# New slot tables for a software-pipelined audio tower on one core

**Trace summary.** One profiled execution on the slowest core, in us unless ns is written; L12 is line 12 of the kernel. 1 busy time (PEld: TensorE's weight loads), 2 busy tenths in 40 slices (PEclk: granted clock), 3 DMA queues, 4 the chain that ended last, 5 costly groups with the idle time before them and its releaser, 6 DMA issues.

```text
span 2830.7 us, 69575 instructions
## 1 busy us (share of the span) xinstructions
PE 2614.9 (92%) x26322; PEld 1895.5 (67%) x26322; DVE 2191.4 (77%) x3794; ACT 1698.9 (60%) x3390; POOL 1206.6 (43%) x2059
## 2 busy tenths in 40 slices
PE   4789999999999999999999999999999999999985
PEld 3556777766777776677777667777766777766653
DVE  2678888888888888888888888888888888887630
ACT  1345666656666665666666566666656666665543
POOL 3114334455533445553344555334455533443433
PEclk8889999999999999999999999999999999999977
DMA  2232333332233333323333332333332233222110
GB/s 71 65 77 62 93 97 80 78 87 79 71 98 97 79 79 87 79 71 98 97 79 79 86 79 72 98 97 79 80 85 79 73 98 97 75 77 73 42 44 31
DMA packets 123450, 224.01 MB, mean 79 GB/s; under 512 B 31120, under 2 KB 51152, under 8 KB 123088
## 3 DMA queue, kind: packets, MB, share of 16 engines
q1 hardware_dynamic: 123120, 219.58, 30.2%
HBM read 49.22 MB, written 31.23 MB: 28 GB/s over the span
## 4 chain that ended last, share of the span: by engine, by line
PE 68%; ACT 9%; POOL 8%; issue 6%; DVE 6%; SPq 2%; DMA 1%; POOLq 0%; DVEq 0%; ACTq 0%
PE ring L604 13%; PE product L624 12%; PE product L628 9%; PE scores L590 8%; PE ring L666 5%; PE scores L591 4%; PE ring L695 4%; POOL xf L977 3%; ACT prob L731 3%; PE ring L674 3%; PE ring L691 2%; SPq L504 2%; ACT gT L762 2%; POOL nrm L977 2%; PE ring L678 2%
## 5 line engine op out<-in xcount | busy, mean ns | idle before, releaser
L731 ACT ACTIVATE prob<-ring 128x512 f32<-128x512 f32 (+3 forms) x1600 | 872.9, 590 | 508.9 <-PE ring L604 452.4
L818 DVE MAX8 top<-scores 128x8 f32<-128x626 f32 (+1 forms) x640 | 496.5, 795 | 228.1 <-PE scores L591 227.6
L821 DVE TENSOR_REDUCE most<-scores 128x1 f32<-128x626 f32 (+1 forms) x640 | 495.3, 799 | 116.8 <-PE scores L591 115.8
L868 DVE SCALAR_TENSOR_TENSOR prob<-prob 128x1024 f32<-128x1024 f32 (+3 forms) x480 | 540.1, 1132 | 10.1 <-ACT prob L731 10.1
L624 PE MATMUL product<-prob,val 128*32 128x256 f32 (+1 forms) x7680 | 532.7, 349 | 6.8 <-DVE prob L868 3.2
L628 PE MATMUL product<-prob,ones 128*32 128x256 f32 (+1 forms) x7680 | 518.6, 341 | 0.0
L1037 POOL TENSOR_TENSOR gz<-gz,h_old 128x640 f32<-128x640 f32 x32 | 49.4, 1543 | 859.5 <-ACT gz L765 859.5
L880 DVE RECIPROCAL stage<-stage 128x128 f32<-128x128 f32 (+1 forms) x320 | 291.3, 920 | 74.7 <-ACT stage L741 74.7
L628 PEld LDWEIGHTS product<-prob,ones 128*32 128x32 f32 (+1 forms) x7680 | 243.6, 110 | 107.5 <-issue 1.1
L624 PEld LDWEIGHTS product<-prob,val 128*32 128x32 f32 (+1 forms) x7680 | 183.6, 109 | 183.5 <-issue 54.3
L910 DVE TENSOR_TENSOR lo<-full,hi 128x242 fp32r<-128x242 f32 (+1 forms) x256 | 189.5, 750 | 115.2 <-ACT full L754 103.7
(11 more groups left out here) (141 smaller groups left out, 5334.9 us busy)
## 6 DMA issues: line engine op xcount, KB each, us to landing
spill<-hx SPq DMA_DIRECT2D x32, 640.0 KB, 6.2
hxp<-spill SPq DMA_DIRECT2D x32, 640.0 KB, 5.0
stack1a<-hi SPq DMA_DIRECT2D x256, 78.2 KB, 2.1
stack1b<-hi SPq DMA_DIRECT2D x256, 78.2 KB, 2.1
stack2a<-hi SPq DMA_DIRECT2D x256, 78.2 KB, 2.1
stack2b<-hi SPq DMA_DIRECT2D x256, 78.2 KB, 2.1
expert<-experts SPq DMA_DIRECT2D x32, 514.5 KB, 3.6
h_old<-h SPq DMA_DIRECT2D x32, 320.0 KB, 3.5
```

Of the source, the lines that this page charges most:

```text
L731: act.activation(prob[0:m, plan.place_in(phase, b, BLOCKS, RING), heads[0]:heads[-1] + 1, 0:n_c], ring[0:m, n % BANKS, 0:len(heads) * n_c] ...
L818: dve.max(top[0:m, k, :], src).then_inc(scores_free, 1)
L821: dve.tensor_reduce(most[0:m, k:k + 1], src, AX.X, ALU.max, negate=True).then_inc(scores_free, 1)
L868: dve.scalar_tensor_tensor(here, here, KEPT, here, ALU.is_ge, ALU.mult).then_inc(masked, 1)
```

**Starting point.**

| quantity | value |
|---|---|
| time, median of 3 runs | 2842.52 us (2839.23 to 2850.93) |
| profiled execution: time | 2832.94 us |
| profiled execution: span | 2830.7 us |
| TensorE (PE) busy | 2614.9 us, 92% of the span |
| VectorE (DVE) busy | 2191.4 us, 77% |
| ScalarE (ACT) busy | 1698.9 us, 60% |
| GpSimd (POOL) busy | 1206.6 us, 43% |
| PE on the chain that ended last | 68% |
| DMA, mean | 79 GB/s |

**Computes.**

```python
h = einsum('bnl,lk->bnk', frames * w, Wm)              # 32 x 626 x 128
# attention part, on _layernorm(h)
Q1, K1, V1 = heads(x)                                   # 4 heads of 32
local = merge(local_attn(Q1, K1, V1, 5)) @ Wo1.T + bo1  # only the 5 largest scores of a row
Q2, K2, V2 = heads(local)
glob = merge(global_attn(Q2, K2, V2)) @ Wo2.T + bo2     # softmax over all 626
h = h + layernorm(x + glob) * gamma + beta
# network part, on _layernorm(h)
x_attn = layernorm(x) @ attn_w.T + attn_b + x
y = gelu(x_attn @ fc1_w[e].T + fc1_b[e]) @ fc2_w[e].T + fc2_b[e]
h = h + gelu(y @ next_w.T + next_b)
```

**Modification.** Every slot table has new entries; the functions that read them stay. Two entries change in more than their slot: the statistics of the front's rows (`stats_h`) go from slot 8 of X for batch +1 to slot 39 of Y for batch +2, and `next` part 0 from slot 4 of X for batch -4 to slot 31 of Y for batch -3.

```diff
@@ -80,86 +80,89 @@
 
     UNITS = {
         X: {
-            4: [("next", -4, 0)],
-            7: [("next", -4, 1)],
+            1: [("next", -4, 1)],
             9: [("turn_n", -3, 0)],
-            12: [("mix", -3, 0)],
-            13: [("q2", -1, 0)],
-            14: [("turn_n", -3, 1)],
-            15: [("k2", -1, 0)],
-            16: [("up", -3, 0)],
-            18: [("up", -3, 1), ("up", -3, 2), ("rows2", -2, 1)],
-            19: [("up", -3, 3)],
-            21: [("q2", -1, 1), ("mix", -3, 1)],
-            24: [("v1", 0, 0)],
-            25: [("k2", -1, 1)],
-            28: [("v1", 0, 1), ("up", -3, 4)],
-            33: [("up", -3, 5)],
-            35: [("turn", 1, 0)],
-            36: [("rows1", 0, 0)],
-            38: [("up", -3, 6)],
-            39: [("up", -3, 7)],
+            11: [("mix", -3, 0), ("turn_n", -3, 1)],
+            14: [("v1", 0, 0), ("q2", -1, 0)],
+            15: [("rows2", -2, 1)],
+            18: [("mix", -3, 1)],
+            19: [("k2", -1, 0)],
+            20: [("up", -3, 0), ("up", -3, 1)],
+            21: [("q2", -1, 1), ("k2", -1, 1)],
+            23: [("up", -3, 2)],
+            29: [("up", -3, 3)],
+            30: [("up", -3, 4), ("up", -3, 5)],
+            35: [("up", -3, 6)],
+            36: [("v1", 0, 1)],
+            37: [("rows1", 0, 0)],
+            38: [("up", -3, 7)],
         },
         Y: {
-            3: [("turn", 1, 1)],
-            5: [("mdct", 2, 0)],
-            7: [("mdct", 2, 1), ("rows1", 0, 1)],
-            9: [("q1", 1, 0), ("q1", 1, 1)],
+            2: [("turn", 1, 0)],
+            6: [("mdct", 2, 0)],
+            7: [("turn", 1, 1)],
+            12: [("q1", 1, 0)],
             14: [("wo2", -2, 0)],
-            16: [("wo2", -2, 1)],
-            19: [("k1", 1, 0)],
-            20: [("down", -3, 0), ("k1", 1, 1)],
-            21: [("down", -3, 1)],
-            25: [("v2", -1, 0)],
-            36: [("v2", -1, 1)],
-            38: [("rows2", -1, 0)],
+            15: [("q1", 1, 1)],
+            17: [("wo2", -2, 1)],
+            18: [("rows1", 0, 1)],
+            20: [("mdct", 2, 1)],
+            22: [("k1", 1, 0)],
+            23: [("k1", 1, 1)],
+            26: [("down", -3, 0)],
+            27: [("down", -3, 1)],
+            31: [("next", -3, 0)],
+            32: [("rows2", -1, 0)],
+            36: [("v2", -1, 0)],
+            38: [("v2", -1, 1)],
         },
     }
 
 
     S_AT = (
-        (1, 3, 5, 7, 9, 13, 14, 15, 17, 19, 21, 23, 25, 25, 28, 30, 32, 34, 36, 38),
-        (0, 1, 3, 5, 6, 7, 8, 9, 11, 15, 19, 21, 22, 24, 24, 27, 30, 33, 37, 37),
+        (2, 6, 7, 7, 8, 10, 12, 14, 15, 19, 19, 21, 22, 22, 24, 26, 27, 32, 34, 37),
+        (0, 1, 3, 6, 7, 7, 9, 12, 16, 18, 22, 22, 23, 24, 26, 27, 28, 34, 34, 40),
     )
 
     T_AT = (
-        (5, 5, 7, 8, 8, 9, 10, 12, 16, 16, 21, 23, 24, 25, 25, 28, 29, 31, 31, 34, 35, 35, 36, 38, 39),
-        (2, 8, 8, 8, 11, 15, 16, 16, 20, 21, 22, 22, 24, 24, 25, 25, 28, 28, 31, 32, 34, 36, 37, 41, 42),
+        (5, 5, 6, 7, 7, 8, 10, 10, 13, 17, 18, 19, 23, 23, 24, 25, 25, 28, 31, 32, 32, 36, 38, 39, 39),
+        (3, 7, 7, 10, 10, 11, 13, 15, 20, 20, 22, 23, 23, 26, 26, 27, 28, 30, 32, 35, 38, 38, 40, 40, 45),
     )
 
-    M_AT = (9, 13, 16, 20, 22, 22, 27, 31, 34, 37, 38, 40, 42, 46, 48)
+    M_AT = (7, 7, 14, 22, 23, 25, 32, 36, 38, 39, 40, 40, 40, 48, 49)
 
     V_AT = (
-        (14, 15, 20, 22, 22, 26, 26, 33, 35, 35, 39, 39, 41, 41, 41),
-        (20, 21, 28, 29, 31, 33, 33, 40, 40, 43, 45, 46, 51, 51, 52),
+        (16, 16, 21, 21, 21, 24, 34, 34, 34, 34, 39, 39, 39, 39, 42),
+        (22, 24, 24, 25, 32, 34, 34, 40, 40, 43, 46, 46, 50, 51, 51),
     )
 
     O_AT = (
-        (24, 36, 46),
-        (31, 41, 52),
+        (22, 34, 41),
+        (32, 42, 53),
     )
 
     I_AT = (
-        (30, 32, 35, 38, 48),
-        (33, 37, 46, 46, 56),
+        (23, 25, 36, 38, 43),
+        (34, 42, 47, 48, 54),
     )
 
     D_AT = (
-        (34, 39, 50),
-        (39, 48, 58),
+        (34, 41, 53),
+        (43, 50, 58),
     )
 
     JOBS = {
         X: {
-            8: [("stats_h", 1, 0)],
-            13: [("limits2", -2, 1)],
-            32: [("limits1", 0, 0)],
+            11: [("limits2", -2, 1)],
+            34: [("limits1", 0, 0)],
+            37: [("limits1", 0, 1)],
         },
         Y: {
-            2: [("limits1", 0, 1), ("gelus", -3, 0)],
-            18: [("stats_hh", -2, 0)],
-            30: [("limits2", -1, 0)],
-            32: [("stats_h2", -2, 0)],
+            1: [("gelus", -3, 0)],
+            21: [("stats_hh", -2, 0)],
+            27: [("limits2", -1, 0)],
+            31: [("stats_h2", -2, 0)],
+            39: [("stats_h", 2, 0)],
         },
     }
```

**Estimate beforehand.** It took TensorE to bound the kernel and summed 0.5 us for turned rows, 0.2 us for maxima and exponentials and 0.1 us for longer runs to 0.8 us, times 30: 24 us off 2842, giving 2818 us, range 2775 to 2860.

**Effect.** The edit saved 2.5% of the run time.

| | before | after |
|---|---|---|
| time, median | 2841.43 us (2839.23 to 2850.93, 4 runs) | 2772.66 us (2768.70 to 2779.22, 4 runs) |
| profiled execution: time, span | 2832.94 us, 2830.7 us | 2771.63 us, 2769.5 us |
| TensorE (PE) busy | 2614.9 us, 92% | 2578.5 us, 93% |
| VectorE (DVE) busy | 2191.4 us | 2145.7 us |

The changed kernel takes 0.9754 of the time, with a 95% interval of 0.9725 to 0.9783: 69 us less, where 24 us less was forecast and 2775 us was the lower end of the range.

The account below looks back on a forecast made before the run.

Parts of the forecast that it names:

- What it can win is idle time: On TensorE, moved instructions can win only idle time: 2.8 us an iteration, 85 us over some 30 iterations, as a ceiling.
- Entering a run costs little: At starts of TensorE's runs of weight blocks: opening products cost 0.3 us an iteration, so longer runs win 0.1 us at most.
- The wait for the turned rows shrinks by 0.5 us: Last normalisation: h2's statistics come one slot sooner, turns stay at slot 9, saving 0.5 of 0.9 us an iteration.
- The statistics "only lengthen leads": Statistics of the front's rows, moved one phase on, only lengthen leads; no gain was put in for them.
- The waits for maxima and exponentials: 0.2 us less: TensorE's waits for VectorE's maxima and ScalarE's exponentials: paired score sets against more work between pairs, 0.2 us won.
- The prediction's case for a slower kernel: Four-block runs hold TensorE 5 us, starving VectorE and ScalarE; 1 us more waiting an iteration, 2870 us; slower by over 0.5%: 0.22.
- Moved units "only lengthen leads" of the transfers: Moved units in the slot tables only lengthen leads; transfers of the stacks keep 18 slots or more.
- The length of an iteration: A profiled stretch of 80.6 us, with TensorE busy 77.77 us, was taken as about one iteration.
- Head and tail are hardly touched: At the kernel's start and end, chains of waits hardly depend on order; no gain was put in.

**Why the prediction was wrong.**

The main cause of the gain: TensorE changes less often between products of 128x32 (the blocks of weights) and products of full width, 15 runs of blocks an iteration for 19. Splitting four runs again in the changed kernel, and nothing else, cost 43 us of its 69 us (49 us when both kernels are taken relative to the kernel before as it ran beside them). A second cause was found in a copy of the kernel before with merged runs and later turned rows: taking 1.04 us of statistics out of VectorE's longest stretch of work without a pause, 21 us in every iteration, brought 29 us (22 to 26 us relative to the kernel before). In the changed kernel that stretch is 16 us; that this is what gives the rest of the gain there is argued, not tested.

- **"What it can win is idle time", 2.8 us an iteration.** This step failed. TensorE's busy time fell too, from 79.7 to 78.5 us an iteration with the same instructions, and idle time only from 2.9 to 1.9 us. The Trainium skill, "Perfetto Trace Analysis", Tensor Engine Instruction, says that the end of a TensorE instruction in the profile is computed from its size, not observed. By that rule a stall can pass for busy time; the trace agrees: in a kernel of TensorE's products alone, two stretches of 113.6 and 133.9 us with the same products in another order are both busy for 100%.
- **"Entering a run costs little", 0.3 us for all runs of an iteration and 0.1 us to win.** This is the step that cost the forecast most. It compared the mean durations of products at the head of a block with those behind, 388 and 379 ns. The cost lies between starts: 0.31 us for 0.20 us where a run ends, 0.25 us for 0.14 us behind the first score. The kernel of products alone gave 0.335 us for each run, so four runs fewer are 1.34 us an iteration, about 41 us, for the 0.1 us that was put in. The Trainium skill, "TensorEngine Tiling (Array Packing)", Key Properties, says that changing the tiling mode drains TensorE. The measurements agree with such a drain at both ends of a run; no run here separates it from the loading of weights of another width.
- **The wait for the turned rows shrinks by 0.5 us.** It went altogether, 0.93 us an iteration. But this wait had no value of its own: with the runs merged and the turn moved behind it, the wait vanished from a kernel that took 2808.9 us against 2811.8 us without that move, because a wait of 1.7 us for a masking took its place. The profile names the last of several things that TensorE would have waited for; behind them stood VectorE.
- **The statistics "only lengthen leads".** Wrong as a rule. At the place that the change chose for them they moved nothing in the old tables (with the runs merged, 2813.0 us for 2811.8 us). In a real gap of VectorE, with merged runs and later turned rows in both kernels, the move was worth 29 us. What counted was whether they left the long stretch.
- **The waits for maxima and exponentials: 0.2 us less.** Exponentials went as a wait (2.7 us in six iterations to none listed). Maxima went from 4.1 to 11.4 us in 491 us, 1.2 us an iteration more. The prediction's case for a slower kernel had priced such waits at 1 us, but the way to them was another: it had VectorE starved by four blocks in a run and then behind. With the runs split again, none of them longer than three blocks, the waits for maxima were 12.1 us. Nor do four blocks hold TensorE for 5 us: in the changed kernel they take 3.6 us with 256 columns and 1.7 us with 114. That the size came out is luck.
- **Moved units "only lengthen leads" of the transfers.** Nearly. TensorE waited for the transfer of the limits twice in 491 us, 0.7 us in all; before, no such wait is listed.
- **The length of an iteration.** It was taken as 80.6 us and was 82.6 us; busy time and idle time of one were so too small by a few per cent. This did not decide anything.
- **Head and tail are hardly touched.** About right: outside of 25 full iterations the changed kernel gained 7 us of the 61 us by which the profiled spans differ (8 us more ahead of them, 15 us less behind).

The effects do not add up simply. Merging runs of blocks brought 25 us in the old tables and splitting them cost 43 us in the new ones, against 41 us from the switch alone. The reading that fits is that in the old tables a faster TensorE runs into VectorE's long stretch and loses part of what it saved; this is argued from the traces, not tested apart. The three edits to the old tables (runs merged, turned rows later, statistics in the gap) reach 49 us. About 20 us of the 69 stay unassigned to single entries of the tables: the changed kernel's stretches of VectorE without a pause are 16 and 14 us, and none of its maskings is drawn out, but neither half of its tables could be tried alone, since each half with the other's old tables took 2965.4 and 3073.6 us.

VectorE's longest stretch in the changed kernel begins and ends so (its timeline):

```profile
1046.32 2.42 DVE L871 SCALAR_TENSOR_TENSOR prob<-prob 128x1024 f32<-128x1024 f32 x2 [0.39 <-ACT prob L734]
...
1061.77 0.81 DVE L824 TENSOR_REDUCE most<-scores 128x1 f32<-128x626 f32 x1
1064.49 0.81 DVE L824 TENSOR_REDUCE most<-scores 128x1 f32<-128x626 f32 x1 [1.91 <-PE scores L594]
```

**What to carry to other kernels.**

Where TensorE bounds a kernel and changes between narrow column tiles and full width, count the runs: each cost a third of a microsecond here, and the spacing of starts shows it where busy shares and durations do not. Before a wait is priced, look for the other engine that is busy on end just before it: taking away the named wait can then be worth nothing (0.9 us an iteration here), and work taken out of that stretch can be worth most of its own length (1.04 us here, for some 0.9 us an iteration), until the next wait takes over. Moving work only helps if it leaves the stretch, so look for a gap in that engine's timeline first.

**What was not expected of the hardware.**

- The pair of changes between tile widths at the two ends of a run of 128x32 products cost 0.33 to 0.34 us, equally beside products of 104x128 with 256 columns and of 128x128 with 384 columns, at full clock.
- VectorE's instructions of one form differ in length by what GpSimd does. The cast of limits at 998.45 us took 1.54 us, one of a quarter of its size at 1021.29 us 0.15 us; GpSimd ran an addition of 1.55 us from 998.41 us. One masking took 1.53 us, beside a GpSimd addition of 1.55 us from 1015.68 us, and 0.61 us in the kernel with the statistics in the gap, where no GpSimd addition runs beside it. The cast ended within 0.05 us of its addition, and this masking 0.5 us behind its own. The Trainium skill, "SBUF — State Buffer", Terms, says that VectorE and GpSimd share a pair of ports that one of them holds for a whole instruction. These durations fit that rule. The longest masking took 2593 ns before and 1228 ns in the changed kernel, whose VectorE is busy 46 us less in all.
